# A 32-expert layer with its shared experts first, its routing beside them, and its last product with tokens on partitions

### Which function is being tuned?

```python
TOPK, E, H = 4, 32, 128
def _L0_ffn_ref(x, router_w, router_bias, gate_w, up_w, down_w, sgate_w, sup_w, sdown_w):
    import jax, jax.numpy as jnp
    import numpy as np
    TOPK = 4
    B, T, D = x.shape
    flat = x.reshape(B * T, D)
    logits = flat.astype(jnp.float32) @ router_w.T + router_bias
    scores = jax.nn.softmax(logits, axis=-1)
    topk_scores, topk_idx = jax.lax.top_k(scores, TOPK)
    topk_scores = topk_scores / jnp.clip(topk_scores.sum(axis=-1, keepdims=True), 1e-12, None)
    h = jax.nn.silu(jnp.einsum('nd,ehd->neh', flat, gate_w)) * jnp.einsum('nd,ehd->neh', flat, up_w)
    expert_out = jnp.einsum('neh,edh->ned', h, down_w)
    sel = jnp.take_along_axis(expert_out, topk_idx[:, :, None], axis=1)
    out = (sel * topk_scores.astype(flat.dtype)[:, :, None]).sum(axis=1)
    out = out + jax.nn.silu(flat @ sgate_w.T) * (flat @ sup_w.T) @ sdown_w.T
    return out.reshape(B, T, D)
...
x = _layernorm(x + _L0_ffn_ref(x, ...), axis=-1)
```

### Which lines change?

The stages for logits, `top_weights` and `spread_rows` are gone. One stage does all: TensorE makes the logits and then goes on to the four shared experts at once, and VectorE puts the steps of the routing between their `hidden` products. All experts' weights are ordered at the start of this stage, the shared ones first. The shared down products are as before (512 columns, bank 6). For a routed expert `hidden` is the stationary operand and `down` the moving one, in four tiles of 128 tokens, so that the result has tokens on partitions and goes to bank 4 or 5. VectorE multiplies it by the tile's column of weights and adds it to `total` in SBUF, four instructions an expert. The down product of a routed expert comes two steps after its inner products (`LAG`), and `hidden` has four slots instead of two. At the end four products with the identity turn `total` and add it onto bank 6. The `pick` and `parts` products are left out.

```diff
--- before.py
+++ after.py
@@ -1201,8 +1201,9 @@
 
 def l0_ffn(core):
 
+
     nc, io = core.nc, core.io
-    E, SH = 32, 4
+    E, SH, TOP = 32, 4, 4
     x = core.xT
     with ExitStack() as mem:
         sb = lambda shape, name="work", dtype=F32: core.buffer(mem, shape, name, dtype)
@@ -1210,79 +1211,132 @@
         router, rbias = core.weights("router", mem, l0_ffn_weights)
         fetch_experts = lambda g: core.fetch(f"experts{g}", [(t[:, g:g + 4, :], io["L0_ffn_" + n][:, g:g + 4, :])
                                                             for t, n in ((gate, "gate"), (up, "up"), (down, "down"))])
-        fetch_experts(0)
+        fetch_experts(E)
         core.need("router")
-        logits, w = sb([P, TILES, E], "logits"), sb([P, TILES, E], "weights")
-        with core.stage("logits_done", "logits_out") as (block, logits_done, logits_out):
-            @block.tensor
-            def _(pe):
-                for t in range(TILES):
-                    mm = nc.tensor.matmul(core.bank(0)[:, E * t:E * t + E], x[:, P * t:P * t + P], router, start=True, stop=True)
-                mm.then_inc(logits_done, 1)
-
-            @block.vector
-            def _(dve):
-                dve.wait_ge(logits_done, 1)
-                nc.vector.tensor_tensor(logits, core.bank(0)[:, 0:E * TILES].rearrange("p (t e) -> p t e", e=E),
-                                        rbias.unsqueeze(1).broadcast_to([P, TILES, E]), ALU.add).then_inc(logits_out, 1)
-        pick = sb([96, E, P], "pick", BF16)
-        top_weights(core, logits, E, 4, True, w, pick)
-        parts = spread_rows(core, mem, w, E)
-
-        U, R = E + SH, E
-        act_out, hidden = sb([P, 2, BLK], "gated"), sb([P, 2, BLK], "hidden")
-        for g in range(4, E + SH, 4):
+        for g in range(0, E, 4):
             fetch_experts(g)
         core.start_ahead()
-        with core.stage("inner_done", "silu_done", "hidden_ready", "down_done", "dve_step") as \
-                (block, inner_done, silu_done, hidden_ready, down_done, dve_step):
+        logits, rest, w = sb([P, TILES, E], "logits"), sb([P, TILES, E], "rest"), sb([P, TILES, E], "weights")
+        m, best = sb([P, TILES], "row"), sb([P, TILES, 8], "best")
+        RING, LAG = 4, 2
+        gated, hidden, total = sb([P, 2, BLK], "gated"), sb([P, RING, BLK], "hidden"), sb([P, TILES, P], "total")
+
+        U = SH + E
+        expert = lambda i: E + i if i < SH else i - SH
+        with core.stage("logits_done", "shifted", "exp_done", "route_step", "inner_done", "silu_done", "hidden_ready", "shared_done", "down_done",
+                        "weighted", "x_added") as \
+                (block, logits_done, shifted, exp_done, route_step, inner_done, silu_done, hidden_ready, shared_done, down_done, weighted, x_added):
             @block.tensor
             def _(pe):
                 def inner(i):
-                    if i % 4 == 0:
-                        pe.wait_ge(*core.fetched[f"experts{i}"])
+                    if expert(i) % 4 == 0:
+                        pe.wait_ge(*core.fetched[f"experts{expert(i)}"])
                     if i >= 2:
                         pe.wait_ge(hidden_ready, i - 1)
-                    nc.tensor.matmul(core.bank(i % 2), gate[:, i, :], x, start=True, stop=True)
-                    mm = nc.tensor.matmul(core.bank(2 + i % 2), up[:, i, :], x, start=True, stop=True)
-                    if i < R:
-                        mm = nc.tensor.matmul(core.bank(4 + i % 2), pick[:, i, :], parts, start=True, stop=True)
-                    mm.then_inc(inner_done, 1)
+                    nc.tensor.matmul(core.bank(i % 2), gate[:, expert(i), :], x, start=True, stop=True)
+                    nc.tensor.matmul(core.bank(2 + i % 2), up[:, expert(i), :], x, start=True, stop=True).then_inc(inner_done, 1)
 
                 def outer(i):
                     pe.wait_ge(hidden_ready, i + 1)
-                    nc.tensor.matmul(core.bank(6), down[:, i, :], hidden[:, i % 2, :], start=(i == 0),
-                                     stop=(i == U - 1)).then_inc(down_done, 1)
-
+                    if i < SH:
+                        nc.tensor.matmul(core.bank(6), down[:, expert(i), :], hidden[:, i % RING, :], start=(i == 0), stop=(i == SH - 1)).then_inc(shared_done, 1)
+                        return
+                    r = i - SH
+                    if r >= 2:
+                        pe.wait_ge(weighted, r - 1)
+                    for t in range(TILES):
+                        mm = nc.tensor.matmul(core.bank(4 + r % 2)[:, P * t:P * t + P], hidden[:, i % RING, P * t:P * t + P], down[:, expert(i), :],
+                                              start=True, stop=True)
+                    mm.then_inc(down_done, 1)
+
+                for t in range(TILES):
+                    mm = nc.tensor.matmul(core.bank(7)[:, E * t:E * t + E], x[:, P * t:P * t + P], router, start=True, stop=True)
+                mm.then_inc(logits_done, 1)
                 inner(0)
-                for i in range(1, U):
+                for i in range(1, SH + 1):
                     inner(i)
                     outer(i - 1)
-                outer(U - 1)
+                for i in range(SH + 1, SH + LAG):
+                    inner(i)
+                for i in range(SH + LAG, U):
+                    inner(i)
+                    outer(i - LAG)
+                for i in range(U - LAG, U):
+                    outer(i)
+                pe.wait_ge(weighted, E)
+                for t in range(TILES):
+                    mm = nc.tensor.matmul(core.bank(6)[:, P * t:P * t + P], total[:, t, :], core.const["ident"], start=False, stop=True,
+                                          skip_group_check=True)
+                mm.then_inc(shared_done, 1)
 
             @block.scalar
             def _(act):
+                act.wait_ge(shifted, 1)
+                nc.scalar.activation(logits, logits, ACT.Exp).then_inc(exp_done, 1)
                 for i in range(U):
                     act.wait_ge(inner_done, i + 1)
                     if i >= 2:
                         act.wait_ge(hidden_ready, i - 1)
-                    nc.scalar.activation(act_out[:, i % 2, :], core.bank(i % 2), ACT.Silu).then_inc(silu_done, 1)
+                    nc.scalar.activation(gated[:, i % 2, :], core.bank(i % 2), ACT.Silu).then_inc(silu_done, 1)
 
             @block.vector
             def _(dve):
-                link = chained(dve, dve_step)
-                for i in range(U):
+                link = chained(dve, route_step)
+                per = lambda a: a.unsqueeze(2).broadcast_to([P, TILES, E])
+
+                def hide(i):
                     dve.wait_ge(silu_done, i + 1)
-                    if i >= 2:
-                        dve.wait_ge(down_done, i - 1)
-                    ins = nc.vector.tensor_tensor(hidden[:, i % 2, :], core.bank(2 + i % 2), act_out[:, i % 2, :], ALU.mult)
-                    if i < R:
-                        link(ins)
-                        ins = nc.vector.tensor_tensor(hidden[:, i % 2, :], core.bank(4 + i % 2), hidden[:, i % 2, :], ALU.mult)
-                    ins.then_inc(hidden_ready, 1)
-
-                dve.wait_ge(down_done, U)
-                link(nc.vector.tensor_tensor(x, core.bank(6), x, ALU.add))
+                    if SH <= i - RING:
+                        dve.wait_ge(down_done, i - RING - SH + 1)
+                    elif i >= RING:
+                        dve.wait_ge(shared_done, i - RING + 1)
+                    nc.vector.tensor_tensor(hidden[:, i % RING, :], core.bank(2 + i % 2), gated[:, i % 2, :], ALU.mult).then_inc(hidden_ready, 1)
+
+                def weigh(r):
+                    dve.wait_ge(down_done, r + 1)
+                    if r >= 1:
+                        dve.wait_ge(weighted, r)
+                    for t in range(TILES):
+                        out, column = core.bank(4 + r % 2)[:, P * t:P * t + P], w[:, t, r:r + 1]
+                        if r == 0:
+                            ins = nc.vector.tensor_scalar(total[:, t, :], out, column, None, ALU.mult)
+                        else:
+                            ins = nc.vector.scalar_tensor_tensor(total[:, t, :], out, column, total[:, t, :], ALU.mult, ALU.add)
+                    ins.then_inc(weighted, 1)
+
+                dve.wait_ge(logits_done, 1)
+                link(nc.vector.tensor_tensor(logits, core.bank(7)[:, 0:E * TILES].rearrange("p (t e) -> p t e", e=E),
+                                             rbias.unsqueeze(1).broadcast_to([P, TILES, E]), ALU.add))
+                link(nc.vector.reduce_max(m, logits, AX))
+                nc.vector.tensor_tensor(logits, logits, per(m), ALU.subtract).then_inc(shifted, 1)
+                dve.wait_ge(exp_done, 1)
+                link(nc.vector.reduce_sum(m, logits, AX))
+                link(nc.vector.reciprocal(m, m))
+                link(nc.vector.tensor_tensor(logits, logits, per(m), ALU.mult))
+                hide(0)
```

(23 more changed lines are left out.)

### What does the profiler show before the change?

One profiled execution on the slowest core, in us unless ns is written; L12 is line 12 of the kernel. 1 busy time (PEld: TensorE's weight loads), 2 busy tenths in 40 slices (PEclk: granted clock), 3 DMA queues, 4 the chain that ended last, 5 costly groups with the idle time before them and its releaser, 6 DMA issues. The chain is left out here.

```text
span 1654.7 us, 25053 instructions; the slowest of 8 cores (1605.1 to 1654.7 us)
## 1 busy us (share of the span) xinstructions
PE 1314.3 (79%) x8628; PEld 811.6 (49%) x8628; DVE 867.0 (52%) x1912; ACT 792.3 (48%) x1454; POOL 248.0 (15%) x140
## 2 busy tenths in 40 slices
PE   4796869984979888898889989988945487968864
PEld 1784744442546455373553643734722244635843
DVE  4432434434844673956839538566324595434342
ACT  3212331123857664855748448456423485714342
POOL 1310000000013430703307006033000000001010
PEclk8775768876979898998998778987755698958795
DMA  2000035002000020020200200202016620400000
GB/s 53 11 1 1 1 98 165 1 2 75 2 1 1 1 81 1 0 80 0 80 0 0 80 0 0 80 0 80 0 38 196 190 85 2 157 1 1 1 1 2
DMA packets 42364, 64.79 MB, mean 39 GB/s; under 512 B 7239, under 2 KB 33729, under 8 KB 40849
## 3 DMA queue, kind: packets, MB, share of 16 engines
q1 hardware_dynamic: 41057, 63.36, 12.4%
q10 hardware_dynamic: 1232, 0.50, 0.1%
HBM read 52.78 MB, written 11.08 MB: 39 GB/s over the span
## 5 line engine op out<-in xcount | busy, mean ns | idle before, releaser
L1899 POOL TENSOR_TENSOR cosed<-cosed,sined 128x1024 f32<-128x1024 f32 (+1 forms) x48 | 106.7, 2223 | 408.0 <-DVE sined L1869 408.0
L1471 PE MATMUL ps<-work,prob 128*128 128x128 f32 (+1 forms) x768 | 123.5, 287 | 17.6 <-ACT prob L1509 10.1
L1471 PEld LDWEIGHTS ps<-work,prob 128*128 128x128 f32 (+1 forms) x768 | 97.4, 150 | 59.1 <-ACT prob L1509 36.7
L1739 PE MATMUL ps<-Wqkv,shifted 128*128 128x512 f32 x192 | 111.4, 716 | 18.9 <-PEq L145 18.1
L1810 ACT COPY values<-ps 64x512 f32<-64x512 f32 x192 | 111.4, 580 | 11.4 <-PE ps L1748 9.5
L1748 PE MATMUL ps<-Wqkv,shifted 128*64 128x512 f32 x384 | 111.3, 683 | 3.1 <-ACT values L1810 3.1
L1535 DVE TENSOR_REDUCE top<-ps 128x1 f32<-128x512 f32 (+1 forms) x128 | 72.7, 580 | 62.8 <-PE ps L1462 62.8
L1509 ACT ACTIVATE prob<-ps,top 128x154 f32<-128x154 f32 (+1 forms) x192 | 83.7, 495 | 22.0 <-DVE top L1535 21.5
L1462 PE MATMUL ps<-keys,queries 72*128 72x512 bf16 x128 | 53.2, 426 | 44.7 <-DMA keys<-keys_parts 26.6
L1436 ACT COPY turned<-ps 128x512 f32<-128x512 f32 (+1 forms) x128 | 73.8, 578 | 22.3 <-PE ps L1471 21.8
L1754 PEld LDWEIGHTS ps<-work,cosed 128*128 128x128 f32 x384 | 48.1, 157 | 70.0 <-issue 28.0
(11 more groups left out here) (519 smaller groups left out, 2871.7 us busy)
## 6 DMA issues: line engine op xcount, KB each, us to landing
Wqkv<-in_L_ffn_Wqkv SPq DMA_DIRECT2D x7, 1536.0 KB, 9.1
relative<-rows SPq DMA_DIRECT2D x32, 288.0 KB, 4.9
window<-relative SPq DMA_DIRECT2D x16, 512.0 KB, 6.9
table<-in_c_xpos SPq DMA_DIRECT2D x7, 512.0 KB, 7.2
Wo<-in_L_ffn_Wo SPq DMA_DIRECT2D x6, 512.0 KB, 4.9
gate<-in_L_ffn_gate SPq DMA_DIRECT2D x9, 256.0 KB, 6.7
up<-in_L_ffn_up SPq DMA_DIRECT2D x9, 256.0 KB, 7.2
down<-in_L_ffn_down SPq DMA_DIRECT2D x9, 256.0 KB, 7.7
```

Of the source, the lines that this page charges most:

```text
L1471: mm = nc.tensor.transpose(turned_at(i)[:, g, k, :], prob[:, i % PR, g, a:a + m], core.const["ident"])
L1739: mm = nc.tensor.matmul(made(kind)[:, BLK * half:BLK * half + BLK], xs[:, WIN + P * t:WIN + P * t + P], Wqkv[:, INNER * kind + BLK * half: ...
L1899: nc.gpsimd.tensor_tensor(cosed[:, s % 4, 0:width], cosed[:, s % 4, 0:width], sined[:, 0:width], ALU.add).then_inc(added, 1)
```

### How fast was the old version?

| what | value |
| --- | --- |
| time, median of 3 runs | 1606.86 us |
| span of the profiled execution (slowest core, 3) | 1654.7 us |
| span and granted clock of core 0 | 1640.5 us, 0.815 |
| span and granted clock of core 6 | 1605.1 us, 0.837 |
| TensorE busy, slowest core | 1314.3 us, 79% |
| VectorE busy, slowest core | 867.0 us, 52% |
| ScalarE busy, slowest core | 792.3 us, 48% |
| VectorE, `hidden` times Silu, 128x512, line 1278 | 691 ns each, 36 |
| VectorE, product of a 128x128 PSUM tile and another, line 613 | 292 ns each |
| ScalarE, Silu, 128x512, line 1269 | 597 ns each, 36 |
| `hidden` idle before line 1278 | 76.7 us, all ended by ScalarE |
| down product's TensorE idle before it, line 1254 | 0.6 us in all |

### What did the forecast say?

TensorE was taken to set the loop's pace, with VectorE and ScalarE waiting. Gains of 9.8 + 6.8 less 0.6 and 2.5 made 13.5 us, so 1606.9 became 1593.4 us; predicted 1593.5 us, range 1588 to 1600 us.

### What happened to the run time?

The kernel now needs 1.2% more time.

The changed kernel takes 1631.11 us (median of 5 runs), the kernel before 1606.86 us: the ratio is 1.0118, with a 95% interval of 1.0079 to 1.0158. One of the five runs, 1747.23 us, was in the chip's slower state and stands in the median but not in the ratio, by which the change costs 19 us and not the 24 us between the medians. Forecast were 1593.5 us, so the time moved to the wrong side.

The account below looks back on a forecast made before the run.

Parts of the forecast that it names:

- The start of the layer: Loop start: first gate product waits only for logits and first weights, at 224.0 instead of 233.78 us, gaining 9.8 us.
- The routed steps: 32 routed steps of the layer's loop, TensorE-paced: 6.8 us gained, 0.6 us lost, from 2.76 to 2.56 us a step.
- dropping the spreading product: Each routed step loses the weight-spreading product, about 0.21 us at full clock, 6.8 us over 32 steps.
- narrower products: Routed down product as eight 128-column matmuls takes 0.87 us against about 0.85 us for two wide ones; 0.6 us lost in all.
- The end of the layer: After the last routed steps: last weighing and turning of `total` stand alone, less waiting is saved; about 2.5 us net lost.
- The two parts named: At the layer's end: last weighing, 1.3 us, and turning of `total`, 0.9 us in eight matmuls, both standing alone.
- the waiting that was to be saved: At the layer's end: less waiting for the last `hidden`, a saving given no size of its own.
- All later stages simply start earlier: Stages behind the layer: the change only moves their start earlier; no cost for them in the sum.
- The strongest way to the slower side: Routed down products: loading stationary `hidden` not hidden, 1.7 us instead of 0.87, 27 us more, 1621 us; chance of slower 0.04.

### Why was the prediction wrong?

The main cause is the place of a later loop in TensorE's program. The change makes that program 330 instructions longer ahead of the six-fold loop of `l1_ffn`, and from its new place the loop's 1761 instructions no longer stay loaded. With the unchanged kernel's loop moved to such a place and nothing else altered the time was 1631.19 us, 1.0123 of the kernel before; the changed kernel took 1631.11 us, 1.0118 of it; and the changed kernel with its loop moved back took 1599.9 us, 0.9934 of it. The kernel before took 1606.86 us, and 1606.11 us with its own loop pinned at the good place. TensorE's program was loaded in 37 and 38 pieces of 16 KB with the loop at the good place and in 82 and 83 at the other. That the two slow medians agree within 0.1 us is chance.

**The start of the layer, forecast as a gain of 9.8 us: right.** Instead of waiting for the whole routing, the first gate product waits only for its weights. In the kernel before with its loop pinned, on core 6, it came 14.6 us after the first router product (217.58 to 232.19 us); after the change 5.2 us (216.19 to 221.34 us). That is 9.5 us. The transfer of the weights ended this wait, as forecast. The rows of the kernel before, loop pinned, core 6, from the first router product to the last addition:

```profile
217.58 1.89 PE L1220 MATMUL ps<-router,work 128*128 128x32 f32 x8 [0.93 <-PEq L145]
...
232.19 2.05 PE L1246 MATMUL ps<-work,gate 128*128 128x512 f32 x2 [0.98 <-PEq L145]
...
334.95 0.69 DVE L1285 TENSOR_TENSOR work<-ps,work 128x512 f32<-128x512 f32 x1 [1.22 <-PE ps L1254]
```

**The routed steps, forecast as 6.8 us gained by dropping the spreading product and 0.6 us lost to narrower products: right.** 233 matmuls, twelve a step, took 50 us on core 6 at granted clock 1.00: 2.58 us a step, where 2.76 us was the step before and 2.56 us was forecast. That is 5.8 us over 32 steps, against the 6.2 us of the forecast. Sixteen 128-column matmuls with a stationary tile each were done in 1.95 us; their loads are hidden. VectorE was busy for two thirds of the time, so the four weighing instructions a step cost nothing in the loop.

**The end of the layer, forecast as 2.5 us lost: near in size, but by luck.** The two parts named, 1.3 us of weighing and 0.9 us of turning, make only 2.2 us, and the waiting that was to be saved would have lessened them. I took one weighing of 1.3 us to stand alone; in fact three experts' weighing runs on end for 3.58 us after the last `hidden`, part of it beside the last down products, and the turning of the total takes 1.2 us until the addition begins. From the first gate product to the last addition it was 102.8 us before and 99.5 us after, so 3.2 us were gained where the terms had made 3.7 us. Against the 5.8 us gained in the routed steps that leaves 2.6 us lost.

In all the layer, from its first router product to its last addition, became 12.7 us shorter on core 6; from normalisation to normalisation it became 11.5 us shorter in the mean of eight cores (129.8 to 118.3 us, with both loops at the good place). Forecast were 13.5 us.

**"All later stages simply start earlier": this step failed.** It put at nothing what the change does to every stage behind the layer. They have the same instructions, but the sequencer must bring them in, and where a loop lies in the program decides how often. The trace before already held the fact that mattered: queue 8 loaded nothing in four whole iterations, so all of TensorE's loop was being kept, with no sign of how much room was left. The trace after has 83 such loads in place of 37. Queue 8 brings 16 KB a time, 256 instructions. With the body pinned within seven blocks, nothing was loaded again; with the body reaching into an eighth, nine loads came in each iteration, on all eight cores. The sharp cost is at the jump back: TensorE stood still for about 6.3 us there (31.7 us over five jumps), against 2.9 us (14.4 us). Five jumps make 17 us of the 23 us by which depths 2 to 6 grew (526.3 to 549.5 us, the kernel before at the two slots). Most of the rest lies inside the iterations: from the first product of one to its last it took 103.3 us against 102.3 us in the mean, at a granted clock of 0.91 to 0.96 against 0.92 to 0.97. Whether the loads or the clock made this 1 us was not separated.

The Trainium skill, "Runtime: NRT & Kernel Launch", section "Instruction fetch mechanics", says that TensorE's instruction memory is a FIFO of 128 KiB, 2048 instructions, refilled in blocks of 16 KiB, and that a taken branch whose target isn't in the present window forces a fetch before execution goes on. The trace agrees with the size of a block (0.61 MB in 37 loads) and with the stall at the jump. It differs on the window, which the page gives as two pages: seven blocks of loop body were kept here over whole iterations. And a body of 1761 instructions, below that size of 2048, was fetched anew when it touched eight blocks: in these runs the blocks touched decided, and not the length. Nine loads for eight blocks would fit a sequencer that also fetches one block ahead, which would leave seven of eight for the body. That is a reading of the counts, and no run tried other slots.

**The strongest way to the slower side was the wrong one.** It was that the load of `hidden` as stationary operand is not hidden and each down product takes twice as long, at 1621 us. Sixteen narrow products took 1.95 us, so there was no such cost, and the slowdown came from a place that the forecast had not looked at.

**What stays open.** With both loops at the good place the change is worth 6.2 us on the slowest core (1606.11 to 1599.9 us), and not the 11.5 us of the layer. About 3 us came back in the other stages, with the loop at either place: 1.7 and 1.1 us (loops at the good place and at the other) in the two attentions of the second layer, and 1.6 and 0.7 us in the cross-attention of the fourth. In this last, from normalisation to normalisation, a core took either about 62 us, nearly always at granted clock 0.81, or 63 to 64 us at 0.75 to 0.76. With the loop at the good place six of eight cores took the longer time in the changed kernel and none in the kernel before; with the loop at the other place it was four and one. What decides this was not tested. What remains is within the scatter of the slowest core.

### What carries over to other kernels?

Where a kernel holds a hardware loop, every change to the length of the code ahead of it, however far, can move the loop within the blocks in which the program is loaded; count the loads of the instruction queue and the wait at the jump back before and after. Pin the loop's first instruction to a slot from which the body touches as few blocks as it can, and only then judge a change by its time: here the pin turned a change from 1.2% slower to 0.7% faster. Here two slots of one body were run, so try the slot before you trust it. The reckoning inside the layer by matmul starts was good to a microsecond on the core it was read from, but it says nothing of what the program's length does elsewhere.

### What did the runs show of the hardware that was not expected?

TensorE kept the kernel before's loop body of seven blocks (1761 instructions from slot 8) without loading any of it again, and reloaded the same body, nine blocks an iteration, when it started at slot 96: 37 against 82 loads, and 1606.11 against 1631.19 us. Pinning the loop by itself cost nothing that could be measured (0.9983, 0.9952 to 1.0015). The loads themselves hardly show in the DMA figures, at 0.3% of 16 engines' time against 0.2%; their number and the wait without a releaser, "issue", at the first product of an iteration give them away.
